# A two-layer attention and mixture-of-experts kernel: the place of the up projection in TensorE's step of the second expert stage

## What was changed

In TensorE's step of the second expert stage the up projection of tile j+3 is issued right after the turns of tile j, ahead of the rows and of the down projection, and no longer at the step's end. Nothing else is changed: no other engine's program, no buffer, no semaphore.

```diff
                 if ok1(j):
                     pe_hidden(pe, M1, j, s)
+                if ok1(j + 3):
+                    up(j + 3, 1 - s, e_up)
                 if ok1(j + 4):
                     rows(j + 4, s)
                 if ok1(j - 1):
                     down(j - 1, 1 - s, e_down)
-                if ok1(j + 3):
-                    up(j + 3, 1 - s, e_up)
```

## The program it belongs to

```python
def _L1_ffn_ref(x, Wr, br, W1, b1, g1, be1, W2, b2, g2, be2):
    # E = 8 experts, K = 2 of them for each token, D = 128, F = 512
    xt = x.reshape(-1, D)
    logits = xt @ Wr + br
    p = jax.nn.softmax(logits, axis=-1)
    probs, idx = jax.lax.top_k(p, K)
    probs = probs / probs.sum(axis=-1, keepdims=True)
    h = jnp.einsum('td,edf->etf', xt, W1) + b1[:, None, :]
    h = _layernorm(jax.nn.relu(h), g1, be1)
    y = jnp.einsum('etf,efd->etd', h, W2) + b2[:, None, :]
    y = _layernorm(jax.nn.relu(y), g2, be2)
    gate = (jax.nn.one_hot(idx, E, dtype=x.dtype) * probs[..., None]).sum(axis=1)
    out = jnp.einsum('te,etd->td', gate, y)
    return out.reshape(B, S, D)
...
x = x + _L1_attn_ref(xn, ...) + _L1_ffn_ref(xn, ...)
```

## Where the time went without the edit

| | |
|---|---|
| Time, median of 3 | 738.19 us |
| Lowest and highest | 733.89 and 739.34 us |
| Span of the profiled execution | 735.4 us |
| Busy in the span: TensorE | 677.4 us (92%) |
| VectorE | 518.8 us (71%) |
| ScalarE | 444.8 us (60%) |
| GpSimd | 221.2 us (30%) |
| Mean granted TensorE clock | 0.980 |
| Hidden tiles turned (L648), first to last start | 418.6 to 542.6 us |

### Its profile

The page is one execution under the profiler, slowest core; times in us unless marked ns, Lnnn a source line. Parts: engine busy times, 40 slices in busy tenths (PEclk is TensorE's granted clock), DMA queues, the critical chain, the costliest instruction groups (busy, mean ns, idle before and its releaser), DMA issues.

```text
span 735.4 us, 17004 instructions
## 1 busy us (share of the span) xinstructions
PE 677.4 (92%) x4636; PEld 445.6 (61%) x4637; DVE 518.8 (71%) x1896; ACT 444.8 (60%) x1197; POOL 221.2 (30%) x365
## 2 busy tenths in 40 slices
PE   3899999998698999999999699999989999999996
PEld 1677777766455565665656366666665656656563
DVE  6586555558458798778787666666648788787885
ACT  2533343355345757667676687777857676766754
POOL 2617000057053017700000045555557782000000
PEclk9899999999799999999999999999999999999999
DMA  8961111112900001100000011111101100000011
GB/s 263 299 196 53 30 47 43 33 38 63 366 1 1 1 8 53 55 11 0 0 0 0 18 37 44 42 40 39 36 25 49 51 18 0 0 0 0 1 29 30
DMA packets 47566, 37.18 MB, mean 51 GB/s; under 512 B 4833, under 2 KB 41505, under 8 KB 47394
## 3 DMA queue, kind: packets, MB, share of 16 engines
q1 hardware_dynamic: 44450, 30.34, 13.8%
q0 software_dynamic: 3072, 6.30, 2.8%
HBM read 24.30 MB, written 12.32 MB: 50 GB/s over the span
## 4 chain that ended last, share of the span: by engine, by line
PE 66%; DVE 12%; ACT 8%; issue 7%; POOL 3%; DMA 2%; SPq 1%; DVEq 0%; ACTq 0%; POOLq 0%
PE bank L655 9%; PE bank L426 8%; PE bank L330 6%; PE bank L376 6%; PE bank L389 6%; PE bank L648 5%; PE bank L808 4%; PE bank L642 4%; PE bank L349 4%; PE bank L640 4%; PE bank L439 3%; ACT pr L496 3%; DVE prT L404 3%; PE bank L658 2%; POOL xn L1238 2%
## 5 line engine op out<-in xcount | busy, mean ns | idle before, releaser
L496 ACT ACTIVATE pr<-sm,nmax 128x128 f32<-128x128 f32 (+3 forms) x272 | 149.9, 553 | 121.3 <-DVE nmax L551 120.8
L551 DVE CUSTOM_DVE_ANT_0 sm<-bank,maskw 128x128 f32<-128x128 f32 (+3 forms) x272 | 122.5, 487 | 14.5 <-issue 11.6
L389 PE MATMUL bank<-ident,pr 128*128 128x128 f32 x680 | 109.2, 286 | 16.0 <-DVE prT L404 7.1
L389 PEld LDWEIGHTS bank<-ident,pr 128*128 128x128 f32 x680 | 74.4, 142 | 60.9 <-DVE nmax L551 34.1
L562 DVE TENSOR_SCALAR pr<-pr,rinv 128x128 f32<-128x128 f32 (+3 forms) x272 | 101.0, 411 | 5.1
L376 PE MATMUL bank<-kT,qT 64*64 64x128 f32 (+3 forms) x1024 | 100.2, 462 | 0.0
L655 PE MATMUL bank<-wreg,hT 128*128 (+1 forms) x624 | 83.1, 276 | 1.2 <-ACT ys L748 0.6
L655 PEld LDWEIGHTS bank<-wreg,hT 128*128 128x128 f32 x624 | 75.7, 192 | 1.8 <-issue 1.6
L426 PE MATMUL bank<-prT,vv 128*64 128x128 f32 (+3 forms) x512 | 76.0, 439 | 0.0
L648 PEld LDWEIGHTS bank<-ident,sm 128*128 128x128 f32 x312 | 35.2, 140 | 58.7 <-ACT sm L858 38.4
L426 PEld LDWEIGHTS bank<-prT,vv 128*64 128x64 f32 x512 | 35.3, 136 | 51.8 <-issue 47.3
(11 more groups left out here) (192 smaller groups left out, 1185.1 us busy)
## 6 DMA issues: line engine op xcount, KB each, us to landing
xs<-sorted SPq DMA_DIRECT2D x62, 64.0 KB, 1.7
made<-ys SPq DMA_DIRECT2D x62, 64.0 KB, 1.5
sorted<-zeros SPq DMA_DIRECT2D x1, 2560.0 KB, 15.4
wreg<-in_L_ffn_W_dram SPq DMA_DIRECT2D x1, 2048.0 KB, 9.5
wreg<-in_L_ffn_b_dram SPq DMA_DIRECT2D x1, 2048.0 KB, 13.9
wreg<-in_L_ffn_w_gate_dram SPq DMA_DIRECT2D x1, 1792.0 KB, 10.0
wreg<-in_L_ffn_w_up_dram SPq DMA_DIRECT2D x1, 1792.0 KB, 13.7
wreg<-in_L_ffn_w_down_dram SPq DMA_DIRECT2D x7, 256.0 KB, 6.5
```

What stands on the lines that cost most here:

```text
L389: mm = nc.tensor.transpose(bank[4 + g % 2][:, at:at + P], pr[:, par, h, q_off(qt) + kt * P:q_off(qt) + (kt + 1) * P], ident[:, :])
L496: nc.scalar.activation(pr[:, par, h, q_off(qt):q_off(qt) + n], sm[:, qt % 2, h, 0:n], ACT.Exp, bias=nmax[:, par, c:c + 1], scale=-1.0, acc ...
L551: nc.vector.tensor_tensor_reduce(sm[:, qt % 2, h, 0:n], scores_at(qt, h), maskw[:, T - n:T], A.scale, 3e38, ALU.add, ALU.min, nmax[:, par, ...
```

## Forecast, written ahead of the run

The prediction took TensorE to bound the second expert stage, with ScalarE's eviction and scaling bare after the change: 36 steps times 1.03 us is 37 us, and 738.2 and 37 give 775 us, range 767 to 785.

## Measured

Run time went up by 4.5%.

| | before | after |
|---|---|---|
| Time, median of 4 each | 737.29 us | 769.96 us |
| Lowest and highest | 733.89 to 739.34 | 768.71 to 773.14 |
| Ratio after to before, 95% interval | | 1.0448 (1.042 to 1.0475) |
| Span of the profiled execution (its time: 770.25 us after) | 735.4 us | 768.3 us |
| Mean granted TensorE clock | 0.980 | 0.978 |

The change made the kernel slower by 4.5%, 32.7 us by the medians.

A forecast was written before the change was run, and what follows sets the result against it.

The forecast's parts named there:

- The mechanism: Second expert stage: nothing left between down projection and next turns, so TensorE waits for ScalarE's eviction and scaling, 1.13 us.
- In the second expert stage TensorE sets the time.: Second expert stage before the change: TensorE bounds the step, 3.24 us each, busy for 19.46 of 20 us.
- The down product ends 3.14 us after the turns began, then TensorE waits 1.13 us: 4.27 us a step, 1.03 more than 3.24: Second expert stage, changed step: TensorE's 3.14 us of work plus a bare 1.13 us wait, 1.03 us more a step.
- 36 of the 40 steps: Second expert stage: steps with both up and down projection and turns behind them; 36 times 1.03 is 37 us.
- It could be more through the clock.: Second expert stage: TensorE busy 74% of a step might get a lower clock; a tenth off would be 11 us.

## Looking back

### Why the prediction was right

It said slower, 775 us in 767 to 785; measured were 769.96 us. The mechanism held. The cost of a step was too large and the filling of the pipeline was left out, and these two misses had opposite signs.

**The main cause.** In the changed order TensorE has nothing between the down projection and the next step's turns. ScalarE evicts the down product and then, in program order, scales the hidden tile that the turns wait for. This round trip, from the end of the down product to the turns, takes 1.07 us as a mean. The up projection used to run under this round trip; now its 0.86 us stand ahead of the down projection, inside the ring, the closed chain of work that sets the length of a step. The step went from 3.19 us (mean of 36) to 4.01 us, 29.6 of the 32.9 us by which the span grew. Shown by three runs: with the rows ahead of the up projection, but the up projection still ahead of the down projection, the step stayed at 4.0 us (time 765.15 us); with ScalarE scaling first and evicting after, the step was back at 3.19 us and the time at 739.88 us (ratio 1.0045 to before); with half of the scaling left out in the changed kernel, the time fell by 8.9 us, 0.21 us in each step.

**"In the second expert stage TensorE sets the time."** Half true. TensorE was busy for 19.46 of 20 us, but the round trip was just as long as the up projection that ran beside it, and halving the scaling in the kernel before, with all of TensorE's work as it was, took 7 us off (ratio 0.9906). Its turns had been starting with a bare weight load, one that no matmul covers, of 0.20 us, since they waited for the scaling to the last moment. An engine busy for 97% of the time was on a ring through another engine.

**"The down product ends 3.14 us after the turns began, then TensorE waits 1.13 us: 4.27 us a step, 1.03 more than 3.24".** This is the term of the sum that was mis-sized: 4.01 us were measured, 0.82 more than 3.19. The 3.24 us were the mean of seven steps; over 36 it is 3.19, which made the forecast smaller by 0.05 a step. The 4.27 us were too large by 0.26. The down product ends 2.95 us after the turns began, as the up projection takes 0.86 us in its new place and not 1.05, and the round trip takes 1.05 us in most steps, 1.07 as a mean (1.13 was one of the longer ones). The 0.19 us are a weight load that lies bare when a full tile follows the one-row matmul that closes the down product. In the old order that was the up projection; in the new one it is the turns, which wait anyhow. With the one-row matmul put at the start of the down product, the changed kernel had the load back in the middle of TensorE's work: the four chunks took 1.10 us in place of 0.89 and a step 4.20 us in place of 4.00; the time was 776.77 us (ratio to before 1.0496, where the changed kernel has 1.0448).

**"36 of the 40 steps".** Right in number, but the sum left the filling of the pipeline out, and 3.0 us went there, from the first rows to the second tile's turns: 12.9 us in place of 9.8. Up projection ahead of the next rows means that the rows and their copy of each new tile wait for the up projection of the one before; with the rows ahead again the filling took 9.6 us and the time was 765.15 us. TensorE's clock stood at 0.50 in part of that stretch (416 to 421 us) in place of 0.95; about 1 us of the 3 goes with that, as a run in the changed order, with the one-row matmul first, had 0.73 there and filled in 11.9 us. That two misses, 37 for 29.6 us and nothing for 3.0 us, had opposite signs brought the total closer than its terms were, and that is luck.

**"It could be more through the clock."** Not in the steady steps: the granted clock was 1.00, the level of 2.4 GHz, with TensorE busy for 14.51 of 20 us. In this stage it fell in the filling only.

### What to carry to other kernels

Before work on a busy engine is moved, find what runs under which round trip: write down the ring that closes a step, the chain from an instruction back to itself one step later, and ask of each piece whether it stands inside the ring or beside it. A piece that moves from beside it to inside it costs its whole length (here 0.86 us a step), though no engine does more work. And price a moved matmul in its new place, by its neighbours there, not with the time that it has in the old one.

### What the runs showed of the hardware

A change between one-row and full weight tiles (the one-row weights are a row of ones, with which the shift row is added to the down product) cost TensorE about 0.2 us each way in this kernel: the one-row matmul, two records, takes 0.41 us of the chain, behind the full chunks as behind the rows, where two records of the full chunks take 0.22 us (0.89 for eight), and a full load behind it lies bare, 0.19 us on the up projection (1.05 against 0.86 us) and 0.21 us on the chunks (1.10 against 0.89); a weight load of the chunks by itself takes 192 ns. Behind full tiles the loads run under the matmuls: the eight loads of the four chunks are busy for 0.97 us, and the chunks take 0.89 us of the chain, loads and all. The Trainium skill ("TensorEngine Tiling (Array Packing)", Key Properties) says that changing the tiling mode, and not just the tile, drains TensorE; that the one-row weights count as another mode was not tried by itself, but the bare loads agree with it.

A matmul whose input comes exactly when the engine is free still pays its weight load: 0.20 us on the turns (0.66 against 0.46 us of the chain), seen when the scaling was shortened. In the profile's names the weight tile stands last (`ones_f` in the one-row matmul, `sm` in the turns), so the turns' weights seem to be the hidden tile itself. Whether a load of weights that are there long before would also wait for the matmul's other input, no run here shows.
